# GpSimd takes two of the quantising copies, weights and a bias row move, one product is split: a post-norm decoder layer on eight cores

## Chip, cores and metric

The program runs on the eight cores of one Trainium2 chip. Each core works on 8 of the 64 sequences (512 of the 4096 rows), with no exchange between cores. The metric is the device time of one execution in microseconds, which is that of the slowest core; of several runs the median is taken. Engines are named as in the profile: PE is TensorE (matmul), DVE VectorE, ACT ScalarE, POOL GpSimd, and SP the engine that issues the DMAs.

## What is computed

One decoder layer with three sublayers, each followed by a layer norm: an attention whose mask leaves every key equally weighted (so it comes down to a mean over the 64 keys), a cross attention with 8 heads of 8 channels and rotary positions over 256 columns, and a feed-forward part with quantised activations and ternary weights. In short, with the biases and gains of the inputs:

```
x = layernorm(x + mean_over_keys(x Wv) Wo + bo)
x = layernorm(x + xattn(x, ctx))              # softmax(q k / sqrt 8) v, then Wo
def bitlinear(x, w, b):                       # per row
    xn = x * rsqrt(mean(x*x) + eps)
    s  = 127 / max|xn|
    xq = clip(round(xn * s), -128, 127) / s
    wq = clip(round(w / mean|w|), -1, 1) * mean|w|
    return xq @ wq.T + b
h = gelu(silu(bitlinear(x, w1, b1)))          # 256 -> 1024
h = layernorm_affine(h, ln_g, ln_b)
x = layernorm(x + bitlinear(h, w2, b2))       # 1024 -> 256
```

## The kernel before

A core's 512 rows are four tiles (0 to 3) of 128 rows by 256 columns. Every engine has one instruction stream, written out by hand in the order in which the calls stand at the end of that engine's block; each instruction waits on named semaphores, and everything behind a waiting instruction waits with it. Nothing reorders the streams.

In attention, scores of two heads and batches at a time go to PSUM, ACT takes exponentials of 128x1024 (32 of them), and PE weighs the values. Into this stretch the rest of a tile's attention is woven, three steps later than its scores: `turn_o` (PE) turns the weighed values, `scale_o` (DVE) divides by the sums, `turn_back` (PE) turns them back, `keep_rows` (ACT) copies them out of PSUM, `project_out` (PE) multiplies by Wo, and `second_sum` (DVE, its first instruction at line 1184) adds bias and residual and makes the statistics. All of these share one PSUM bank, `misc`, so PE's next `turn_o` waits for the `second_sum` of the tile before. `power2` (POOL, 424) makes the inverse deviation of a row, `second_norm` (DVE, 1198 to 1214) normalises and quantises the tile to `xq`, `split_u` (POOL, 363 and 367) splits a scale into three parts, `add_b2` (POOL, 431) adds the last bias to the tile's residual, `turn_tokens` (PE, 811) and `keep_tokens` (DVE, 1220) turn `xq`. POOL's order for each tile is `power2`, `split_u`, `add_b2`; b2 itself comes as one row spread to 128 partitions, sent by SP behind b1's nine rows (line 312).

The weights are rounded on POOL (`round_weights`, 437, four quarters of 128x1024) and brought to -1, 0, 1 on DVE (`hold_weights`, 1165 and 1168, one pair for each quarter).

In the feed-forward part, `up` (PE, 827 and 829) multiplies a tile by w1 in two halves of 512 columns, `silu` and `gelu` (ACT) follow, `hidden_mean` and `hidden_power` (POOL) make a row's mean and inverse deviation, `sum_deviations` (ACT) its variance, `centre_hidden` (DVE, 1243) and `hidden_norm` (DVE, 1251, then the maximum at 1254) apply the norm, `hidden_multiplier` (DVE) makes the quantiser's factor, and `quantise_hidden` writes the row rounded to f16, in two halves on DVE (1269) for tiles 0, 1 and 3, and in one instruction on ACT (586) for tile 2. `turn_hidden` (PE, 844) turns these, `keep_hidden` (ACT, 579) copies them out of PSUM, `down` (PE, 859) multiplies by w2. Then come the third sum, its statistics, the power on POOL and the last norm.

## Time and profile before

| | us |
|---|---|
| median of 3 runs | 112.11 (111.91 to 112.54) |
| the profiled execution | 108.18 |
| span of its slowest core, core 4 | 106.4 |
| spans of all cores | 103.0 to 106.4 |
| busy on core 4: PE / DVE / ACT / POOL | 81.0 / 68.9 / 74.2 / 53.5 |

A span runs from a core's first to its last instruction. The busy times are means over stages which are bound by different engines, so they don't tell what bounds the program. A timeline row gives start, duration, engine, line, operation, output and inputs, shapes, and in brackets how long the engine idled before it and what ended that.

### The profile page before, as it was taken

The page shows a single profiled execution, that of the slowest core. Times are in us where ns is not written, and L with a number is a line of the kernel's source. Part 1 is how long each engine was busy: PE and PEld are TensorE (multiplying, and loading weights), DVE is VectorE, ACT ScalarE, POOL GpSimd, SP SyncE. Part 2 cuts the span into 40 slices and gives each one's busy share as a digit, 9 for nine tenths or more (in the row PEclk, how much of TensorE's full clock was granted, in tenths as well). Part 3 has the DMA queues.
Part 4 walks back from the last instruction along what each step waited for, and adds up shares of the span by engine and source line. Part 5 has one row for each costly group of instructions (what it writes and reads, how often), then busy time and mean ns, then how long its engine had stood idle before and what let it go on. Part 6 is the DMA issues. An engine that isn't in the chain of part 4 may idle for free.

```text
span 106.4 us, 2112 instructions; the slowest of 8 cores (103.0 to 106.4 us)
## 1 busy us (share of the span) xinstructions
PE 81.0 (76%) x702; PEld 52.0 (49%) x702; DVE 68.9 (65%) x203; ACT 74.2 (70%) x113; POOL 53.5 (50%) x115
## 2 busy tenths in 40 slices
PE   4979999987678888889799896889967217976200
PEld 4967898874334435354355334157524114755100
DVE  1010839956998922077864199907899999999920
ACT  5001035958799998996989985059997999898240
POOL 7802268551569899313400545262550278576760
PEclk9997699999999999999999999655999855579955
DMA  1999933314831132321111810000000000000033
GB/s 47 224 195 271 408 123 103 92 51 99 346 102 36 45 79 74 105 58 23 3 12 40 359 40 0 6 0 0 3 0 0 0 0 0 0 0 0 6 102 102
DMA packets 8654, 8.39 MB, mean 79 GB/s; under 512 B 2241, under 2 KB 7362, under 8 KB 8386
## 3 DMA queue, kind: packets, MB, share of 16 engines
q1 hardware_dynamic: 8642, 8.23, 25.5%
q8 instruction: 7, 0.11, 0.6%
q14 instruction: 5, 0.04, 0.2%
HBM read 5.59 MB, written 0.52 MB: 57 GB/s over the span
## 4 chain that ended last, share of the span: by engine, by line
DVE 34%; PE 19%; SPq 14%; POOL 10%; DMA 10%; issue 8%; DVEq 1%; ACT 0%; POOLq 0%
SPq L297 7%; DMA b_s<-b 6%; SPq L311 5%; DVE w_raw L1251 5%; DVE toph L1254 5%; DMA bo_row<-bo_attn 4%; DVE hz L1243 4%; PE score L703 3%; PE score L694 3%; POOL k_full L341 2%; PE score L829 2%; DVE y L1283 2%; DVE stats L1288 2%; PE misc L694 1%; DVE shared L1269 1%
## 5 line engine op out<-in xcount | busy, mean ns | idle before, releaser
L525 ACT ACTIVATE probs<-score 128x1024 f32<-128x1024 f32 x32 | 31.2, 1041 | 2.4 <-PE score L744 2.2
L761 PE MATMUL pv<-probs,v_cols 128*32 128x256 f32 x256 | 17.1, 385 | 3.4 <-ACT o_raw L531 1.9
L761 PEld LDWEIGHTS pv<-probs,v_cols 128*32 128x32 f32 x256 | 7.0, 109 | 9.9 <-ACT probs L525 4.2
L661 PE MATMUL score<-ones_mean 128*128 128x128 f32 x52 | 10.5, 354 | 1.5 <-DVE mean_block L1305 1.5
L661 PEld LDWEIGHTS score<-ones_mean 128*128 128x128 f32 x52 | 9.5, 261 | 2.4 <-DVE mean_block L1305 1.5
L403 POOL TENSOR_TENSOR rstd<-var,minus_half 128x1 f32<-128x1 f32 x7 | 3.8, 550 | 6.5 <-DVE var L1052 6.3
L744 PE MATMUL score<-q_stack,k_stack 32*128 32x256 f16 x128 | 6.6, 273 | 0.6 <-issue 0.6
L424 POOL TENSOR_TENSOR rstd<-var,minus_half 128x2 f32<-128x2 f32 x4 | 2.8, 705 | 7.8 <-DVE var L1192 7.8
L431 POOL TENSOR_TENSOR tokens<-tokens,b_s 128x256 f32<-128x256 f32 x4 | 2.9, 724 | 7.2 <-DMA b_s<-b 7.2
L1184 DVE SCALAR_TENSOR_TENSOR y<-misc,bo_col,tokens 128x256 f32<-128x256 f32 x4 | 1.9, 481 | 6.2 <-PE misc L786 6.2
L844 PE MATMUL score<-eye,shared 128*128 128x128 f16 x24 | 2.5, 248 | 4.5 <-DVE shared L1269 3.1
L829 PE MATMUL score<-ternary,xq_t 128*128 128x512 f16 x16 | 5.7, 443 | 0.0
L337 POOL TENSOR_TENSOR x_s<-x_s,bo_attn_s 128x256 f32<-128x256 f32 x4 | 3.0, 782 | 5.2 <-ACT bo_attn_s L596 4.1
L505 ACT COPY v_cols<-score 128x128 f32<-128x128 f32 x8 | 1.8, 279 | 5.3 <-PE score L710 5.3
L341 POOL TENSOR_TENSOR k_full<-k_rot 128x256 f32<-128x256 f32 x4 | 3.9, 974 | 2.5 <-DVE k_rot L1072 2.5
L1251 DVE SCALAR_TENSOR_TENSOR w_raw<-hz,rstdh,ln_b_s 128x1024 f32<-128x1024 f32 x4 | 5.1, 1276 | 0.0
L1243 DVE SCALAR_TENSOR_TENSOR hz<-w_raw,mean_h,ln_g_s 128x1024 f32<-128x1024 f32 x4 | 5.0, 1275 | 0.0
L549 ACT ACTIVATE w_raw<-score,scale 128x1024 f32<-128x1024 f32 x4 | 4.5, 1117 | 0.8 <-PE score L829 0.8
L1254 DVE TENSOR_REDUCE toph<-w_raw 128x1 f32<-128x1024 f32 x4 | 4.9, 1220 | 0.1
L774 PE MATMUL misc<-vo_w_s,o_raw 128*128 128x72 f32 x32 | 4.4, 279 | 0.6 <-DVE y L1184 0.3
L536 ACT COPY o_rows<-misc 128x256 f32<-128x256 f32 x4 | 1.5, 368 | 4.8 <-PE misc L781 4.8
L596 ACT COPY bo_attn_s<-score 128x256 f32<-128x256 f32 x1 | 0.4, 372 | 6.3 <-PE score L970 6.3
(175 smaller groups left out, 215.6 us busy)
## 6 DMA issues: line engine op xcount, KB each, us to landing
w_raw<-w1t SPq DMA_DIRECT2D x1, 1024.0 KB, 10.5
k_stack<-k_parts SPq DMA_DIRECT2D x16, 64.0 KB, 2.0
q_stack<-q_parts SPq DMA_DIRECT2D x16, 64.0 KB, 2.3
w_raw<-w2t SPq DMA_DIRECT2D x1, 1024.0 KB, 6.6
attn_w_s<-attn_w SPq DMA_DIRECT2D x2, 256.0 KB, 5.2
ln_g_s<-ln_g SPq DMA_DIRECT2D x1, 512.0 KB, 7.3
ln_b_s<-ln_b SPq DMA_DIRECT2D x1, 512.0 KB, 9.5
out<-x SPq DMA_DIRECT2D x4, 128.0 KB, 2.4
```

Of the source, the lines that this page charges most:

```text
L297: sp.dma_start(stack[s::SLOTS, :, :], parts[t][:, part, :]).then_inc(stacked[t], 16)
L311: sp.dma_start(b1_rows[row:row + 1, :], b1_parts[:, row % PARTS, :]).then_inc(b1_spread, 16)
L341: nc.gpsimd.tensor_tensor(k_full[t][:, :], k_rot[0][t % 2][:, :], k_rot[1][t % 2][:, :], ALU.add).then_inc(k_summed, 1)
L525: nc.scalar.activation(probs[n % RING][:, :, :], score[n % SCORE_PAIRS][:, :, :], ACT.Exp, scale=SCALE).then_inc(exped, 1)
L549: nc.scalar.activation(hidden[t], pair[:, :, :].rearrange("p a n -> p (a n)"), ACT.Silu, scale=scale1[:, t:t + 1]).then_inc(silu_made, 1)
L661: nc.tensor.matmul(bank[:, 0:P], ones_mean[:, :], ones_mean[:, :], start=True, stop=True)
L744: last = nc.tensor.matmul(bank, k_stack[t][rows, j, keys], q_stack[t][rows, j, :], start=True, stop=True)
L761: last = nc.tensor.matmul(pv[ROWS * i:ROWS * i + ROWS, j // 2, :], v_cols[t][:, half, QUAD * j + i, :], weights, start=(half == 0 and j % ...
L829: last = nc.tensor.matmul(pair[:, half, :], xq_t[t][:, m, :], w1q[:, m, columns], start=False, stop=(m == 1))
L1243: nc.vector.scalar_tensor_tensor(hz[t % 2][:, :], hidden[t], mean_h[:, t:t + 1], ln_g_s[:, :], ALU.subtract, ALU.mult).then_inc(hz_made, 1)
L1251: nc.vector.scalar_tensor_tensor(hy[t], hz[t % 2][:, :], rstdh[:, t:t + 1], ln_b_s[:, :], ALU.mult, ALU.add).then_inc(hy_made, 1)
L1254: nc.vector.tensor_reduce(toph[:, t:t + 1], hy[t], AX.X, ALU.max, apply_absolute_value=True).then_inc(toph_made, 1)
```

## The change

Five edits, all of order or engine:

- The copies that quantise tiles 0 and 1 (`quantise_hidden`) move from DVE to POOL, with a semaphore of their own; PE's `turn_hidden` waits for that one. On POOL they stand behind `hidden_power(1)` and behind `hidden_mean(3)`.
- POOL's `add_b2` of tile 3 moves from between `hidden_mean(2)` and `hidden_mean(3)` to ahead of the first of these copies.
- `hold_weights` for three of the four quarters moves on DVE from behind `second_norm(0)` and later places to ahead of `second_sum(0)`; the fourth stands behind `second_sum(1)`. `second_norm(2)` moves ahead of `keep_tokens(1)`.
- SP sends b2's row behind b1, in the middle of attention, and no longer behind b1's nine rows.
- On PE, `up(1)` is split: the first half of its columns, then `turn_back(3)`, then the second half.

```diff
-        act_gq_made, last_gq_t_kept = sem("act_gq_made"), sem("last_gq_t_kept")
+        act_gq_made, pool_gq_made, last_gq_t_kept = sem("act_gq_made"), sem("pool_gq_made"), sem("last_gq_t_kept")
...
                     sp.dma_start(b1_s[:, :], b1).then_inc(b1_loaded, 16)
+                    sp.dma_start(b2_s[:, :], b2.partition_broadcast(P)).then_inc(b2_loaded, 16)
...
                 sp.dma_start(b1_rows[row:row + 1, :], b1_parts[:, row % PARTS, :]).then_inc(b1_spread, 16)
-            sp.dma_start(b2_s[:, :], b2.partition_broadcast(P)).then_inc(b2_loaded, 16)
...
+            def quantise_hidden(t):
+                pool.wait_ge(mulh_made, t + 1)
+                for half in range(2):
+                    at = slice(INNER // 2 * half, INNER // 2 * half + INNER // 2)
+                    nc.gpsimd.tensor_scalar(gq[t][:, at], hy[t][:, at], mulh[:, t:t + 1], ROUND16, ALU.mult,
+                                            ALU.add).then_inc(pool_gq_made, 1)
...
             hidden_power(1)
+            add_b2(TILES - 1)
+            quantise_hidden(0)
             hidden_mean(2)
-            add_b2(TILES - 1)
             hidden_mean(3)
+            quantise_hidden(1)
             hidden_power(2)
...
+            def up_half(t, half):
+                pair = score[(2, 0, 1, 2)[t]]
+                columns = slice(512 * half, 512 * half + 512)
+                nc.tensor.matmul(pair[:, half, :], u_t[t][:, :], b1_rows[:, columns], start=True, stop=False)
+                for m in range(2):
+                    last = nc.tensor.matmul(pair[:, half, :], xq_t[t][:, m, :], w1q[:, m, columns], start=False,
+                                            stop=(m == 1))
+                if half == 1:
+                    last.then_inc(up_made, 1)
...
+                    elif t < QUANTISED_BY_ACT:
+                        pe.wait_ge(pool_gq_made, 2 * t + half + 1)
                     else:
-                        pe.wait_ge(gq_made, 2 * (t - int(t > QUANTISED_BY_ACT)) + half + 1)
+                        pe.wait_ge(gq_made, half + 1)
...
             turn_o(last)
-            up(1)
+            prepare_up(1)
+            up_half(1, 0)
             turn_back(last)
+            up_half(1, 1)
             project_out(last)
...
             if_wild(dve, dve_wild, 2, lambda: largest_scores(2), calm)
+            hold_weights(0, 0)
+            hold_weights(0, 1)
+            hold_weights(1, 0)
             second_sum(0)
             scale_o(1)
             second_norm(0)
             if_wild(dve, dve_wild, 3, lambda: largest_scores(3), calm)
-            hold_weights(0, 0)
             second_sum(1)
+            hold_weights(1, 1)
             keep_tokens(0)
-            hold_weights(0, 1)
             scale_o(2)
             second_norm(1)
-            hold_weights(1, 0)
-            hold_weights(1, 1)
             second_sum(2)
+            second_norm(2)
             keep_tokens(1)
             last = TILES - 1
             scale_o(last)
-            second_norm(2)
             second_sum(last)
...
             hidden_multiplier(0)
-            quantise_hidden(0)
             hidden_norm(1)
             hidden_multiplier(1)
-            quantise_hidden(1)
             centre_hidden(2)
```

VectorE's stream behind the branch after `scale_o(0)`, before (the branch's last row, then `second_sum(0)`: `y` is its sum, the rows under it its statistics):

```order
L239 UNCONDITIONAL_BRANCH
L1184 SCALAR_TENSOR_TENSOR y<-misc,bo_col,tokens 128x256
L1046 BN_STATS stats<-y 128x6
L1048 BN_AGGR mv<-stats 128x2
L1052 TENSOR_SCALAR var<-mv 128x1
```

and in the changed kernel (`ternary` is the held weight, `w_raw` the rounded one; `second_sum(0)` is now at line 1203):

```order
L239 UNCONDITIONAL_BRANCH
L1184 TENSOR_SCALAR ternary<-w_raw 128x1024
L1187 TENSOR_SCALAR ternary<-ternary 128x1024
L1184 TENSOR_SCALAR ternary<-w_raw 128x1024
L1187 TENSOR_SCALAR ternary<-ternary 128x1024
L1184 TENSOR_SCALAR ternary<-w_raw 128x1024
L1187 TENSOR_SCALAR ternary<-ternary 128x1024
L1203 SCALAR_TENSOR_TENSOR y<-misc,bo_col,tokens 128x256
L1065 BN_STATS stats<-y 128x6
L1067 BN_AGGR mv<-stats 128x2
```

Three pairs of holding instructions now stand ahead of the sum for which TensorE's next `turn_o` waits.

GpSimd's stream in the feed-forward part, the difference (`varh` and `rstdh` are `hidden_power`, `neg_mean` and `mean_h` are `hidden_mean`, `tokens` is `add_b2`, `shared` the quantised rows, `w_raw` the rows of the hidden layer):

```order
 L391 TENSOR_SCALAR varh<-devh 128x1
 L403 TENSOR_TENSOR rstdh<-varh,minus_half 128x1
+L438 TENSOR_TENSOR tokens<-tokens,b_s 128x256
+L415 TENSOR_SCALAR shared<-w_raw,mulh 128x512 x2
 L383 TENSOR_SCALAR neg_mean<-sumh 128x1
 L385 TENSOR_SCALAR mean_h<-sumh 128x1
-L431 TENSOR_TENSOR tokens<-tokens,b_s 128x256
 L383 TENSOR_SCALAR neg_mean<-sumh 128x1
 L385 TENSOR_SCALAR mean_h<-sumh 128x1
+L415 TENSOR_SCALAR shared<-w_raw,mulh 128x512 x2
 L391 TENSOR_SCALAR varh<-devh 128x1
 L403 TENSOR_TENSOR rstdh<-varh,minus_half 128x1
```

Tile 0's copies now stand ahead of the means of tiles 2 and 3, and tile 1's ahead of the powers of tiles 2 and 3.

## Rows read from the trace of the kernel before

**Rows 1.** Cores: span and mean granted clock of TensorE.

```profile
core 1: 103.2 us, clock 0.912
...
core 2: 104.4 us, clock 0.942
...
core 4: 106.4 us, clock 0.880
```

**Rows 2.** Chain that ended last, core 4: start, duration, what it was.

```profile
52.98 6.21 DMA b_s<-b
```

**Rows 3.** Timeline of core 4, GpSimd and VectorE: start, duration, instruction, idling before.

```profile
59.33 0.73 POOL L431 TENSOR_TENSOR tokens<-tokens,b_s 128x256 f32<-128x256 f32 x1 [7.22 <-DMA b_s<-b]
...
60.76 0.41 DVE L1198 TENSOR_SCALAR tokens<-y,mv,rstd 128x256 f32<-128x256 f32 x1 [3.63 <-POOL rstd L424]
```

**Rows 4.** Timeline of core 7, VectorE, the same place and tile 3's scaling.

```profile
60.40 0.41 DVE L1198 TENSOR_SCALAR tokens<-y,mv,rstd 128x256 f32<-128x256 f32 x1 [2.03 <-POOL rstd L424]
...
66.92 0.36 DVE L1173 RECIPROCAL inv_sums<-misc 128x32 f32<-128x32 f32 x1 [0.41 <-PE misc L774]
```

**Rows 5.** Timeline of core 4, SP's queue: tile 1's q parts.

```profile
28.00 2.48 SPq L297 DMA_DIRECT2D q_stack<-q_parts  x4
```

**Rows 6.** Timeline of core 4, VectorE, 41 to 52 us: scaling, sums, one hold.

```profile
41.64 0.42 DVE L1176 TENSOR_TENSOR o_time<-misc,inv_sums 128x256 f32<-128x256 f32 x1
45.70 0.48 DVE L1184 SCALAR_TENSOR_TENSOR y<-misc,bo_col,tokens 128x256 f32<-128x256 f32 x1 [3.64 <-PE misc L786]
...
50.89 0.69 DVE L1165 TENSOR_SCALAR ternary<-w_raw 128x1024 f16<-128x1024 f32 x1 [0.67 <-issue]
51.62 0.43 DVE L1168 TENSOR_SCALAR ternary<-ternary 128x1024 f16<-128x1024 f16 x1
51.96 0.48 DVE L1184 SCALAR_TENSOR_TENSOR y<-misc,bo_col,tokens 128x256 f32<-128x256 f32 x1
```

**Rows 7.** Timelines of core 4, GpSimd, TensorE and ScalarE, 39 to 49 us.

```profile
39.04 4.40 POOL L437 TENSOR_SCALAR w_raw<-w_raw,w_inv 128x1024 f32<-128x1024 f32 x4
...
46.33 1.08 PE L774 MATMUL misc<-vo_w_s,o_raw 128*128 128x72 f32 x8 [0.33 <-DVE y L1184]
...
48.77 1.02 ACT L525 ACTIVATE probs<-score 128x1024 f32<-128x1024 f32 x1 [0.81 <-PE score L744]
```

**Rows 8.** Timelines of core 2, VectorE and TensorE, behind attention.

```profile
67.68 0.42 DVE L1176 TENSOR_TENSOR o_time<-misc,inv_sums 128x256 f32<-128x256 f32 x1
...
68.04 0.38 PE L827 MATMUL score<-b_rows,u_t 9*128 9x512 bf16 x1
...
68.80 0.38 PE L781 MATMUL misc<-vo_w_s,o_time 128*128 128x128 f32 x2
69.64 0.70 PE L786 MATMUL misc<-o_rows,vo_w_s 128*128 128x256 f32 x2 [0.46 <-ACT o_rows L536]
```

**Rows 9.** Timelines of core 1, GpSimd and VectorE at 55 us.

```profile
55.53 0.75 POOL L431 TENSOR_TENSOR tokens<-tokens,b_s 128x256 f32<-128x256 f32 x1 [3.44 <-DMA b_s<-b]
...
55.73 0.84 DVE L1168 TENSOR_SCALAR ternary<-ternary 128x1024 f16<-128x1024 f16 x1
```

**Rows 10.** Timeline of core 4, GpSimd: tile 2's sum of k.

```profile
30.55 1.62 POOL L341 TENSOR_TENSOR k_full<-k_rot 128x256 f32<-128x256 f32 x1 [0.81 <-DVE k_rot L1072]
```

**Rows 11.** Timeline of core 4, VectorE in the hidden rows.

```profile
83.01 0.88 DVE L1269 TENSOR_SCALAR shared<-w_raw,mulh 128x512 f16<-128x512 f32 x2
83.81 1.28 DVE L1251 SCALAR_TENSOR_TENSOR w_raw<-hz,rstdh,ln_b_s 128x1024 f32<-128x1024 f32 x1
...
87.56 2.47 DVE L1243 SCALAR_TENSOR_TENSOR hz<-w_raw,mean_h,ln_g_s 128x1024 f32<-128x1024 f32 x2
89.95 1.28 DVE L1251 SCALAR_TENSOR_TENSOR w_raw<-hz,rstdh,ln_b_s 128x1024 f32<-128x1024 f32 x1
```

**Rows 12.** Groups of instructions: busy time, mean ns, idling before.

```profile
L403 POOL TENSOR_TENSOR rstd<-var,minus_half 128x1 f32<-128x1 f32 x7 | 3.8, 550 | 6.5 <-DVE var L1052 6.3
```

**Rows 13.** Timeline of core 4, ScalarE: tile 2's quantising.

```profile
92.90 1.24 ACT L586 ACTIVATE shared<-w_raw,plus_round,mulh 128x1024 f16<-128x1024 f32 x1 [0.43 <-DVE mulh L1263]
```

More of the change, by code:

```diff
@@ L815, in up, with prepare_up @@
             def up(t):
-                pair = score[(2, 0, 1, 2)[t]]
+                prepare_up(t)
+                up_half(t, 0)
+                up_half(t, 1)
+            def prepare_up(t):
                 after(pe, xq_t_kept, t + 1)
@@ L824, in up @@
                     pe.wait_ge(silu_made, 1)
-                for half in range(2):
-                    columns = slice(512 * half, 512 * half + 512)
-                    nc.tensor.matmul(pair[:, half, :], u_t[t][:, :], b1_rows[:, columns], start=True, stop=False)
-                    for m in range(2):
-                        last = nc.tensor.matmul(pair[:, half, :], xq_t[t][:, m, :], w1q[:, m, columns], start=False,
-                                                stop=(m == 1))
-                last.then_inc(up_made, 1)
+            def up_half(t, half):
[7 more added lines that the diff above has]
+                    last.then_inc(up_made, 1)
             def turn_hidden(t):
```

## The prediction

> **What bounds the kernel now.** I read the spans of the eight cores first [rows 1]: core 4 ends at 106.4 us, core 2 at 104.4, core 1 at 103.2. The time of a run is that of its slowest core, so the first question is what core 4 does that the others don't. The chain of waits answers: after attention it runs through one transfer, b2's row, issued at 52.98 and landing 6.21 us later [rows 2]. GpSimd stands 7.22 us before the addition of b2 to tile 0, and the power that tile 1's norm needs is queued behind that addition; VectorE then waits 3.63 us [rows 3]. The same view of core 7 shows 2.03 us of that wait, and yet VectorE idles another 0.41 us for TensorE a little later [rows 4]. So a wait of up to about 2.4 us is covered by the end of attention, and only a longer one moves the end. From the hidden rows on (77 us), VectorE has no gap until the last product, and ScalarE waits 0.43 us for VectorE before it quantises tile 2 [rows 13]. In attention the exponentials on ScalarE set the pace, with one stall of 0.81 us which comes from VectorE by way of TensorE [rows 7].
>
> **The change part by part.**
>
> *b2's row sent sooner.* It now goes out behind b1, in the stretch in which SP waits for tile 1's q until 28.00 [rows 5]. Its issue is covered by that wait, and even with the landing time of before it is there by 28.00 + 6.21 = 34.2, well ahead of its use behind 50. What covers a late landing of the q parts behind it is the same slack; I take nothing. The wait on GpSimd goes. Worth on the slowest core: at least 106.4 - 104.4 = 2.0 us, since core 2 then ends last; 106.4 - 103.2 = 3.2 against core 1, where the wait was hidden [rows 1].
>
> *Weights held sooner.* Three of the four pairs of holding instructions now stand between tile 0's scaled output and tile 0's second sum. VectorE is free there: scaling ends at 41.64 + 0.42 = 42.06 and the sum starts at 45.70, after 3.64 us of idling [rows 6]. The branch costs 0.67 us, as before the hold at 50.89, and one pair takes 51.96 - 50.89 = 1.07 us, so without hindrance the sum starts at 42.06 + 0.67 + 3 x 1.07 = 45.94, which is 0.24 late. But GpSimd still rounds the last quarter of the weights, until 39.04 + 4.40 = 43.44 [rows 7]. What an instruction of this kind does beside a running one of GpSimd stands on core 1: the second holding instruction, 0.43 us otherwise [rows 6], took 0.84 and ended 0.29 after GpSimd's addition, which ran from 55.53 to 56.28 [rows 9]. So the first hold does its work from 43.44 on; less the 0.14 of start-up that it has behind it, the sum starts at 43.44 - 0.14 + 3.21 = 46.51, or 0.81 late. TensorE waits for exactly this sum before the next turning (0.33 us of idling at 46.33), and ScalarE's 0.81 us of idling at 48.77 hangs on TensorE [rows 7]; no cover is left, so all of attention shifts. Bounds +0.24 and +1.0; I take +0.8. What it removes from VectorE later lay in time in which cores 2 and 7 wait for TensorE anyway: nothing. Moving tile 2's norm ahead of tile 1's kept tokens costs nothing for the same reason.
>
> *First product split.* On core 2 the second half of tile 1's first product starts at 68.04 and the turning back only at 68.80, though VectorE's scaling was over at 67.68 + 0.42 = 68.10 [rows 8]. The turning back can start at 68.2, 0.6 sooner. The projection, however, then stands behind the second half: 68.2 + 0.38 + 0.76 = 69.34 against 69.64. Gain 0.3 us; bounds 0 (if the half is slower than that) and 0.6.
>
> *Quantising on GpSimd.* VectorE loses two pairs of copies; the row after the first pair starts 0.80 us after it, so 1.60 us [rows 11]. ScalarE had only 0.43 us to spare [rows 13], and its sums of squares lead to the powers that end the program: at most 0.43 us can reach the end. On GpSimd no such copy is in the trace. A rounding of 1024 columns takes 4.40/4 = 1.10 us [rows 7], so a half takes 0.55 to 0.6 and a tile 1.2 (estimate). GpSimd does not read freely beside VectorE: its sum of tile 2's k, 128x256, took 1.62 us [rows 10] against 0.73 for an addition of the same size [rows 3], beside two-input instructions of VectorE. Tile 0's copies come free when the last row operation of tile 1 starts; they wait for it, and then run beside the maximum, which reads one input: no cost. Tile 1's copies come free just as the two centring instructions start, which last 2.47 us together [rows 11]. These now end at 87.56 - 1.60 + 2.47 = 88.43; the copies follow to 89.63, and behind them in GpSimd's order stands tile 2's power, 0.55 us plus the small instruction ahead of it and two handovers, together 0.8 [rows 12]. So tile 2's row operation starts at 90.45, where it started at 89.95 before [rows 11]: the 1.6 us turn into a loss of 0.5. The addition of b2 to tile 3, moved ahead of the copies, meets the second centring and can hold up the row operation behind it by some 0.5 more. Bounds -0.43 and +1.2; I take +0.6.
>
> The Trainium skill (SBUF — State Buffer, Who interferes with whom) says that VectorE and GpSimd share one pair of ports as an exclusive lock, and that whichever instruction issues first keeps it for its whole length. Core 1 agrees (0.84 for 0.43), the sum of k does not quite: GpSimd issued first there and was still the one stretched. By the page the first half of tile 1's copies gets in between the two centrings and the delay would be 0.85 in place of 0.5; by the row it is 0.5.
>
> **Sum.** On a core that b2 doesn't hold: +0.8 - 0.3 + 0.6 = +1.1 us. On core 4 the wait goes besides. In the profiled execution core 2 would end last, at 104.4 + 1.1 = 105.5; with the 1.8 us that lie around the span (108.18 - 106.4) that is 107.3 against 108.18, 0.9 less. The median of the timed runs is 112.11, 3.9 above the profiled execution, and no view shows which core is slowest there. I take the worth of b2's wait between the two bounds, nearer to the unhindered core: 2.7. So -2.7 + 1.1 = -1.6, and 110.5 us.
>
> **Rivals.**
> 1. *The two engines hardly collide.* Then the hold costs 0.24, the hidden rows gain ScalarE's 0.43, and the split gains 0.3: -0.5 in place of +1.1, and 112.11 - 2.7 - 0.5 = 108.9. For it: four roundings of GpSimd run at 1.10 us each beside small VectorE work. Against it: rows 9 and 10.
> 2. *Slower: in the timed runs no core is held by b2.* The mechanism is the cover of 2.4 us at the end of attention; where every core's wait is shorter than that, as on core 7, b2's part is worth nothing and the +1.1 stays: 113.2. For it: one core of eight had a longer wait. Against it: that one sets the time, and runs of 112 us are longer, not shorter, than the profiled one. It decides as soon as no core's VectorE waits over 2.4 us there.
> 3. *Gains and losses cancel.* b2 is worth its lower bound, 2.0, and the copies cost their upper one, 1.2: 0.8 - 0.3 + 1.2 - 2.0 = -0.3, and 111.8. For it: the maximum over eight cores hides most of what one core gains.
>
> **How the numbers follow.** What differs by under 0.5% (0.56 us) can't be told from no change here. Forecast 0.50, with a range of its own from 109.4 to 111.7 (0.42 of it faster, 0.08 within the bound); rival 1 0.17, faster; rival 2 0.20 (0.18 slower, 0.02 within); rival 3 0.13 (0.01 faster, 0.10 within, 0.02 slower). Together faster 0.60, same 0.20, slower 0.20. The range reaches into rivals 1 and 2, from 108.6 to 113.0.
>
> **What would show each step.** b2: GpSimd's first addition of b2 starts right behind the split of u, with no wait for a transfer, and the spans of the eight cores lie closer together. Hold: tile 0's second sum starts 4.4 us or more after its scaling's end (3.64 before), the first hold takes over 1 us, and ScalarE's stall near 48.8 grows to some 1.6; if the stall stays at 0.8 or 1.0 the collision is wrong. Split: ScalarE's last copy of rows 0.6 us sooner, tile 3's sum only 0.3. Quantising: GpSimd's second pair of copies ends over 2.5 us after VectorE's multiplier of tile 1, and VectorE idles before tile 2's row operation; if VectorE runs through there, the collision is wrong. The prediction is wrong as a whole if cores without a wait for b2 don't become slower from scaling to end, or if the slowest core was not one held by b2.

## The result, and the profile after

The changed kernel took 111.92 us as the median of 12 runs (110.66 to 113.15). The kernel before, run beside it, took 111.64 (107.23 to 112.84). The ratio is 1.029 with an interval of 1.020 to 1.038: slower by 2 to 4%, where 110.5 us and faster was forecast. The ratio leaves out disturbed runs of both kernels, the medians take in all.

Spans and granted clock of three cores of the profiled execution (111.31 us), against [rows 1]:

```profile
core 0: 109.0 us, clock 0.905
core 1: 102.7 us, clock 0.946
...
core 5: 109.5 us, clock 0.879
```

Core 1 is even shorter than it was, cores 0 and 5 are longer than any core of before (103.0 to 106.4). So the change is looked for twice: in what every core does, and in what singles out the late ones. Every core first. GpSimd on core 1 of the changed kernel (start, duration, instruction, idling before):

```profile
50.23 0.74 POOL L438 TENSOR_TENSOR tokens<-tokens,b_s 128x256 f32<-128x256 f32 x1
...
78.30 2.44 POOL L415 TENSOR_SCALAR shared<-w_raw,mulh 128x512 f16<-128x512 f32 x2 [0.37 <-DVE mulh L1282]
...
82.64 2.57 POOL L415 TENSOR_SCALAR shared<-w_raw,mulh 128x512 f16<-128x512 f32 x2
...
85.57 0.55 POOL L403 TENSOR_TENSOR rstdh<-varh,minus_half 128x1 f32<-128x1 f32 x1
```

b2's addition no longer waits (7.22 us on core 4 of before, [rows 3]). Each pair of quantising copies takes about 2.5 us, and tile 1's pair delays the power behind it. VectorE on the same core:

```profile
39.73 0.42 DVE L1195 TENSOR_TENSOR o_time<-misc,inv_sums 128x256 f32<-128x256 f32 x1
41.05 1.02 DVE L1184 TENSOR_SCALAR ternary<-w_raw 128x1024 f16<-128x1024 f32 x1 [0.90 <-POOL w_raw L444]
...
44.58 0.48 DVE L1203 SCALAR_TENSOR_TENSOR y<-misc,bo_col,tokens 128x256 f32<-128x256 f32 x1
...
64.96 0.42 DVE L1195 TENSOR_TENSOR o_time<-misc,inv_sums 128x256 f32<-128x256 f32 x1
67.20 0.48 DVE L1203 SCALAR_TENSOR_TENSOR y<-misc,bo_col,tokens 128x256 f32<-128x256 f32 x1 [1.82 <-PE misc L795]
...
81.21 2.65 DVE L1262 SCALAR_TENSOR_TENSOR hz<-w_raw,mean_h,ln_g_s 128x1024 f32<-128x1024 f32 x2 [0.17 <-POOL mean_h L385]
86.15 1.28 DVE L1270 SCALAR_TENSOR_TENSOR w_raw<-hz,rstdh,ln_b_s 128x1024 f32<-128x1024 f32 x1 [2.29 <-POOL rstdh L403]
```

Three things can be read off. Tile 0's sum starts 4.85 us behind its scaling (4.06 in [rows 6]), with a first hold of 1.02 us. Tile 3's sum follows its scaling by 2.24 us; on core 2 of before it was 70.38 - 67.68 = 2.70 ([rows 8] have the scaling). And VectorE, which ran through in [rows 11], now idles 2.29 us before tile 2's row operation. ScalarE, to be held against the 0.81 us of [rows 7]:

```profile
47.65 1.02 ACT L534 ACTIVATE probs<-score 128x1024 f32<-128x1024 f32 x1 [1.60 <-PE score L753]
```

Now the late cores. TensorE of cores 1 and 0 at the same place of the program:

```profile
45.20 1.08 PE L783 MATMUL misc<-vo_w_s,o_raw 128*128 128x72 f32 x8 [1.12 <-DVE y L1203]
46.22 1.07 PE L770 MATMUL pv<-probs,v_cols 128*32 128x256 f32 x16
```

```profile
50.40 1.72 PE L783 MATMUL misc<-vo_w_s,o_raw 128*128 128x72 f32 x8 [1.16 <-DVE y L1203]
52.05 1.94 PE L770 MATMUL pv<-probs,v_cols 128*32 128x256 f32 x16
```

Nearly the same idling for VectorE's late sum, and on core 0 the next matmuls take nearly twice as long. The windows around it (busy time of PE, PEld, DVE, ACT and POOL, then the granted clock), core 1 and then core 0:

```profile
45.00:49.00 4.00, 3.80 (x54) 2.21 (x58) 3.56 (x15) 2.40 (x5) 0.78 (x2) 1.00 0.13 4
```

```profile
50.00:54.00 4.00, 3.60 (x28) 2.23 (x32) 3.08 (x11) 1.21 (x2) 0.71 (x1) 0.58 0.13 8
```

On core 0 the clock fell to the lower level, 1.2 GHz, and from y(0) to y(1) it took 1.5 us longer than core 1. Core 5 has another trouble, on ScalarE:

```profile
33.82 1.06 ACT L550 ACTIVATE abs_dump<-w_raw 128x1024 f32<-128x1024 f32 x1 [1.42 <-DMA w_raw<-w2t]
...
39.37 1.03 ACT L534 ACTIVATE probs<-score 128x1024 f32<-128x1024 f32 x1 [1.26 <-PE score L753]
```

w2t, the second weight, landed 8.3 us behind its issue there (5.0 to 7.2 in the trace before). The sum of its absolute values stands among ScalarE's exponentials, which wait with it.

### The profile page after: what moved, and what is told of

It reads as the page before. It is cut to its first block, busy times and chain, and to the rows that moved or that the text cites. A ratio compares the mean times of both kernels' runs of the same rounds, so it can differ in the third digit from the quotient of the medians.

```text
span 109.5 us, 2112 instructions; the slowest of 8 cores (102.7 to 109.5 us)
## 1 busy us (share of the span) xinstructions
PE 80.5 (73%) x702; PEld 51.8 (47%) x702; DVE 67.6 (62%) x199; ACT 74.9 (68%) x113; POOL 59.0 (54%) x119
## 4 chain that ended last, share of the span: by engine, by line
PE 23%; DVE 21%; ACT 15%; DMA 12%; POOL 11%; issue 9%; SPq 4%; POOLq 0%; DVEq 0%; ACTq 0%
DMA w_raw<-w2t 8%; PE pv L770 7%; DMA bo_row<-bo_attn 4%; POOL w_raw L444 4%; ACT w_raw L563 3%; PE misc L783 3%; ACT w_raw L558 3%; PE score L712 2%; DVE w_raw L1270 2%; PE misc L726 2%; ACT L563 2%; POOL shared L415 2%; DVE toph L1273 2%; SPq L297 2%; ACT probs L534 2%
## 5 line engine op out<-in xcount | busy, mean ns | idle before, releaser
L770 PE MATMUL pv<-probs,v_cols 128*32 128x256 f32 x256 | 18.0, 400 | 4.9 <-ACT o_raw L540 3.5
L1089 DVE SCALAR_TENSOR_TENSOR q_rot<-misc,qk_w_s,rope_s 128x256 f32<-128x256 f32 x4 | 1.9, 480 | 5.5 <-PE misc L726 5.5
L391 POOL TENSOR_SCALAR varh<-devh 128x1 f32<-128x1 f32 x4 | 4.8, 1191 | 1.0 <-ACT abs_dump L568 0.7
L550 ACT ACTIVATE abs_dump<-w_raw 128x1024 f32<-128x1024 f32 x4 | 4.3, 1064 | 1.4 <-DMA w_raw<-w2t 1.4
L415 POOL TENSOR_SCALAR shared<-w_raw,mulh 128x512 f16<-128x512 f32 x4 | 4.8, 1206 | 0.6 <-DVE mulh L1282 0.4
L444 POOL TENSOR_SCALAR w_raw<-w_raw,w_inv 128x1024 f32<-128x1024 f32 x4 | 4.4, 1118 | 1.4 <-DVE w_inv L1178 1.4
L363 POOL TENSOR_SCALAR u_parts<-u_col 128x3 bf16<-128x3 f32 x3 | 0.7, 228 | 8.2 <-DVE u_col L1231 8.2
L726 PE MATMUL misc<-tokens,qk_w_s 128*128 128x256 f32 x16 | 5.0, 444 | 0.0
```

The costliest lines, as they stand in the source:

```text
L391: nc.gpsimd.tensor_scalar(varh[:, t:t + 1], devh[:, t:t + 1], 1.0 / INNER, EPS, ALU.mult, ALU.add).then_inc(varh_made, 1)
L415: nc.gpsimd.tensor_scalar(gq[t][:, at], hy[t][:, at], mulh[:, t:t + 1], ROUND16, ALU.mult, ALU.add).then_inc(pool_gq_made, 1)
L444: nc.gpsimd.tensor_scalar(raw, raw, w_inv[:, i:i + 1], ROUND32, ALU.mult, ALU.add).then_inc(w_round, 1)
L726: last = nc.tensor.matmul(misc[:, DIM * i:DIM * i + DIM], w, tokens[t][:, :], start=True, stop=True)
L770: last = nc.tensor.matmul(pv[ROWS * i:ROWS * i + ROWS, j // 2, :], v_cols[t][:, half, QUAD * j + i, :], weights, start=(half == 0 and j % ...
```

## Experiments

Theory W: the loss is in what the change does on every core (holds and copies) and in TensorE's clock; theory C or Q: b2's row, sent early, is in the way of w2t or of the q parts. Each group of runs shared one chip with the kernel before. Since a core's first rotation of q starts anywhere from 13.0 to 19.4 us over all traces, with the same instructions ahead of it, two measures are given. One is the span, as difference to the kernel before on the same chip (with its standard error), for the mean and for the slowest of the eight cores: over all timed runs, and for the mean also over the kept runs, those that the ratio takes in. The other is the length of two stages in the trace, counted from instruction starts, which don't contain the start: scaling of tile 0 to hz(0) ("attention", median of eight cores) and hz(0) to the end. Here o_time(t) is tile t's scaling, y(t) its second sum, hz(0) the first centring of the hidden rows; the weight step is the factor that the rounding of the weights waits for. The ratio is blank where too few runs were kept.

| kernel | ratio, 95% interval | mean span, us | kept runs alone | slowest core | attention | to the end |
|---|---|---|---|---|---|---|
| before | | | | | 32.47 | 29.06 |
| row early alone | 1.006 (1.000 to 1.011) | -0.09 ± 0.18 | +0.43 ± 0.28 | -0.7 | 32.43 | 29.12 |
| holds alone | 1.010 (1.003 to 1.017) | +0.38 ± 0.23 | +0.84 ± 0.30 | -0.2 | 33.25 | 28.99 |
| copies alone | 1.010 (1.004 to 1.017) | +0.91 ± 0.25 | +1.21 ± 0.22 | +0.5 | 32.45 | 30.14 |
| split alone | 0.990 (0.978 to 1.003) | -0.64 ± 0.24 | -0.87 ± 0.43 | -1.3 | 31.98 | 29.00 |
| changed kernel again | 1.026 (1.014 to 1.038) | +1.45 ± 0.29 | +2.16 ± 0.20 | +1.4 | 32.65 | 30.19 |
| fourth hold moved too | | +2.82 ± 0.31 | +2.7, one run | +3.8 | 34.50 | 30.18 |
| split, row ahead of b1's rows | 0.992 (0.983 to 1.001) | -0.79 ± 0.24 | -0.33 ± 0.25 | -1.3 | 31.98 | 29.09 |
| the same, tile 0 on GpSimd | 0.990 (0.974 to 1.006) | -1.10 ± 0.32 | -0.84 ± 0.27 | -1.9 | 31.98 | 29.17 |
| row early, four times | 1.119 (1.110 to 1.129) | +9.8 ± 1.0 | +10.3 ± 1.4 | +11.2 | 32.44 | 29.38 |
| changed, holds back | | +1.08 ± 0.43 | -0.2, one run | +2.0 | 31.98 | 30.12 |
| changed, copies back | 1.018 (1.007 to 1.029) | +0.52 ± 0.30 | +0.96 ± 0.50 | +1.2 | 32.78 | 28.99 |
| tile 0 on GpSimd, again | 0.997 (0.989 to 1.005) | -0.72 ± 0.29 | -0.60 ± 0.23 | -1.0 | 31.98 | 29.24 |
| changed, row ahead of b1's rows | 1.016 (1.010 to 1.022) | +1.46 ± 0.20 | +1.69 ± 0.18 | +1.4 | 32.78 | 29.94 |
| changed kernel, third time | 1.024 (1.013 to 1.034) | +1.62 ± 0.26 | +1.78 ± 0.26 | +2.6 | 32.77 | 30.09 |
| split, row early | | -0.02 ± 0.21 | +0.01 ± 0.16 | +1.5 | 31.98 | 29.19 |
| split, row ahead, again | 1.002 (0.998 to 1.006) | -0.22 ± 0.19 | +0.02 ± 0.17 | -0.2 | 31.98 | 28.89 |

**The four parts, one at a time.** Each is the kernel before with one piece of the change's diff.

*b2's row early alone* (SP: `sp.dma_start(b2_s...)` behind b1).

> The kernel before with one part of the change alone: b2's row is sent right behind b1, nothing else moves. Theory W (the change loses in its waits and its GpSimd copies, the early row itself is a gain): no core's add_b2 waits for b2's transfer any more, the start of o_time(0) to the start of hz(0) is 32.4 us on all eight cores (in the trace before it is 32.4 on seven and 35.6 on core 4), and the time is 1 to 3 us below the kernel before, 105 to 107.5 against its 107 to 108.6. Rival C (the row competes with w2t, which lands later: 5.1 to 8.3 us behind its issue in the trace after, 5.0 to 7.2 in the trace before): w2t takes 7 us or more on at least three cores, the weight step stands more than 24 us behind the first q_rot on two or three of them (23.0 to 23.5 undisturbed), and the time is no better than the kernel before or up to 2 us worse.

The wait went on all eight cores (attention 32.43 to 32.48), and yet the run is no faster, so theory W's 1 to 3 us are missed. Theory C's signs all came: on core 7 w2t took 11.0 us, and ScalarE stood for it:

```profile
36.64 1.06 ACT L541 ACTIVATE abs_dump<-w_raw 128x1024 f32<-128x1024 f32 x1 [4.11 <-DMA w_raw<-w2t]
```

Four cores had w2t at 7 us or more, and two a weight step more than 24 us behind the first rotation. This doesn't say that the row did it: with the split alone, where the row goes late, it was three cores and three.

*Holds alone* (DVE: three `hold_weights` ahead of `second_sum(0)`).

> The kernel before with the holds alone moved ahead of second_sum(0) (and second_norm(2) ahead of keep_tokens(1)). Theory W: y(0) starts 4.5 to 4.9 us behind o_time(0) instead of 4.06, ScalarE's stall ahead of the exponentials becomes 1.3 to 1.6 us instead of 0.81, TensorE idles 0.8 to 1.2 us ahead of tile 1's sums instead of 0.33, and on a core or two its granted clock then falls to 0.5 for some 3 us as on cores 0 and 6 of the trace after; o_time(0) to hz(0) is 32.8 to 33.3 us on most cores free of b2's wait and about 34.5 to 35 where the clock falls; the time is 1 to 3 us above the kernel before. Rival H (the clock's fall on cores 0 and 6 had another cause, a hold costs its own delay and no more): 32.8 to 33.3 on all cores that b2 doesn't hold, no stretch at 0.5 there, and the time is 0.5 to 0.8 us above.

y(0) stands 4.85 to 4.88 us behind the scaling on six cores, 4.53 on two, where the rounding on GpSimd began half a microsecond sooner and was over when the first hold ran (0.69 us). ScalarE's stall on core 3:

```profile
50.06 1.02 ACT L525 ACTIVATE probs<-score 128x1024 f32<-128x1024 f32 x1 [1.62 <-PE score L744]
```

Attention is 0.8 or 0.5 us longer on each core that b2 doesn't hold. No clock fell, which speaks for H in this one trace. b2 held two cores, by 1.0 and 2.7 us.

*Copies alone* (`quantise_hidden(0)` and `(1)` on GpSimd, with `add_b2(3)` ahead).

> The kernel before with the quantising of tiles 0 and 1 alone given to GpSimd. Theory W: hz(0) to the end is 29.7 to 30.2 us on every core (28.7 to 29.6 in the trace before), each GpSimd copy of 512 columns takes 1.2 us, VectorE waits about 2.3 us for rstdh(2), and the time is 0.9 to 1.1 us above the kernel before. Rival Q (the copies took 1.2 us only because of what else was moved, GpSimd's list behind add_b2(3) and the DMAs of this stage): copies of 0.6 to 0.9 us, the wait for rstdh(2) under 1.2 us, and the time within 0.4 us of the kernel before.

Theory W: the median core is 1.1 us longer behind hz(0), with 2.29 us of VectorE's idling on seven cores and 1.50 on core 3. But 1.2 us is no copy's duration. The view of the copies' line on core 1 of the changed kernel (shortest, median, longest in ns):

```profile
L415 POOL TENSOR_SCALAR shared<-w_raw,mulh x4: 692/1174/1787, 78.3 to 84.5; 128x512 f16<-128x512 f32 x4
```

By their overlaps with VectorE in two traces, halves beside a maximum or nothing take 0.69 us, halves that meet a running two-input operation 1.66 to 1.79: they stand until it ends. On core 3 of this run the first half of tile 1 got in between the two centrings. The view of the centrings' line there, and on core 1:

```profile
L1254 DVE SCALAR_TENSOR_TENSOR hz<-w_raw,mean_h,ln_g_s x4: 1264/1302/1707, 77.2 to 87.2; 128x1024 f32<-128x1024 f32 x4
```

```profile
L1254 DVE SCALAR_TENSOR_TENSOR hz<-w_raw,mean_h,ln_g_s x4: 1262/1284/1285, 74.0 to 84.1; 128x1024 f32<-128x1024 f32 x4
```

There VectorE took 1.71 us for 1.28. So whichever is second waits. Which one that is follows from the small instruction ahead of the copies in GpSimd's list, tile 3's mean. On core 1 of the changed kernel, and then on core 3 of this run:

```profile
81.28 1.26 POOL L385 TENSOR_SCALAR mean_h<-sumh 128x1 f32<-128x1 f32 x1
82.64 2.57 POOL L415 TENSOR_SCALAR shared<-w_raw,mulh 128x512 f16<-128x512 f32 x2
```

```profile
86.00 0.19 POOL L385 TENSOR_SCALAR mean_h<-sumh 128x1 f32<-128x1 f32 x1
86.29 3.17 POOL L415 TENSOR_SCALAR shared<-w_raw,mulh 128x512 f16<-128x512 f32 x2
```

On core 1 GpSimd's mean stood until the first centring was over (1.26 us for 0.19), and the copy was issued 0.06 us behind VectorE's second centring. On core 3 the mean was through at once, and the copy stood waiting when the first centring ended. Of the 56 cores in the seven traces with both copies on GpSimd, 51 are like core 1 and five like core 3: in these five the copy went ahead of the second centring each time, and tile 2's row operation comes 0.5 us later than before and not 1.0.

*Split alone* (PE: `up_half(1, 0)`, `turn_back(3)`, `up_half(1, 1)`).

> The kernel before with tile 1's first product alone split around the turning back. Theory W: o_time(3) to y(3) is 2.24 us on cores that b2 doesn't hold instead of 2.70, so o_time(0) to hz(0) is 32.0 instead of 32.4; the time is 0.2 to 0.5 us below the kernel before, less where the core that b2 holds sets it, since there y(3) waits for VectorE. Rival S (the second half, now behind the turning back, makes tile 1's silu late by as much as the split gains): 32.4 stays and the time is within 0.2 us of the kernel before.

The gain is 0.47 us of attention on all cores but one, which b2 holds; rival S falls. In the total the interval, 0.978 to 1.003, doesn't tell it from no change.

**The whole again, one part more, and two versions with the row elsewhere.**

> The changed kernel once more, beside the next kernels. Over all timed runs the spans of the eight cores averaged 105.75 us in the kernel before (31 runs), 105.66 with b2's row early, 106.13 with the holds moved, 106.66 with the quantising on GpSimd and 105.11 with the split alone; the sum of these four differences is +0.6 us. Theory W: whole is more than the parts, since holds and early row together let TensorE's clock fall on a core or two (2 of 8 in the trace after, 0 of 8 with the holds alone): mean span 106.6 to 107.1, so +0.9 to +1.3, and the slowest core 109.5 to 110.5. Rival A (the parts add up): mean span 106.2 to 106.5, slowest core 108.7 to 109.4, no core whose clock falls to 0.5 between y(0) and y(1).

Nearer to theory W: +1.45 us mean, a little over its +0.9 to +1.3, and one core whose clock fell. The surplus over the sum of the parts is smaller than it looks, since the stages add up: holds +0.5 to +0.8, split -0.47, copies +1.05 make +1.1 to +1.4 without any interplay; it is the spans of the single parts, with their standard errors of 0.2, that were low. Over the kept runs the four parts add up to +1.6 us, where the whole has +2.2 and, in its third run, +1.8.

*Fourth hold moved too* (`hold_weights(1, 1)` ahead of `second_sum(0)` as well).

> The changed kernel with the fourth hold, too, ahead of second_sum(0) (it stood behind second_sum(1)). Theory W: each hold is a pair of 0.69 and 0.43 us, so y(0) stands 5.6 to 5.9 us behind o_time(0), TensorE idles 1.9 to 2.2 us ahead of tile 1's sums instead of 0.8 to 1.16, and with that the granted clock falls to 0.5 behind it on nearly all cores (six or more of eight), where it fell on two of eight with an idle of 1.12 to 1.16 and on none of four with 0.80; y(0) to y(1) becomes 6.5 us or more there. Rival H (the fall has nothing to do with this idle): at most two cores of eight, y(0) to y(1) stays near 5.4 on the others.

TensorE idled 1.85 to 2.20 us, and the clock fell on five cores of eight, one fewer than theory W asked, far more than H. Core 7, TensorE, and its window from 48 us on:

```profile
46.41 1.08 PE L783 MATMUL misc<-vo_w_s,o_raw 128*128 128x72 f32 x8 [2.18 <-DVE y L1203]
47.43 1.93 PE L770 MATMUL pv<-probs,v_cols 128*32 128x256 f32 x16
```

```profile
48.00:50.00 2.00, 2.00 (x25) 0.55 (x18) 1.76 (x8) 0.06 (x1) 0.38 (x1) 0.50 0.12 3
```

Over all traces: with an idle of 0.33 us at this place no core of 88 shows the longer stretch behind it, with 0.79 to 1.16 us 6 of 48 do, with 1.85 to 2.20 us 5 of 8. The six are in four of the six traces with three holds moved. By these counts the moved holds make the fall possible, and a longer idling makes it likelier; what decides on a single core isn't shown.

*Split, and the row ahead of b1's nine rows.*

```diff
+            sp.dma_start(b2_s[:, :], b2.partition_broadcast(P)).then_inc(b2_loaded, 16)
             for row in range(PARTS * PARTS):
```

> The kernel before with the split, and with b2's row sent ahead of the nine rows of b1 instead of behind them, so some 6 us sooner and with w2t landed long before. Theory C (the early row's gain was eaten by a later w2t): no core is held by b2, w2t lands as in the kernel before (5 to 7.5 us behind its issue), o_time(0) to hz(0) is 32.0 us on all cores, the mean span is 104.8 to 105.0 (105.11 with the split alone) and the slowest core 107.0 to 107.6 (107.79). Rival N (b2's wait costs nothing on the average): mean span and slowest core as with the split alone, 105.1 and 107.8, or later where the nine rows of b1, sent 0.45 us later, hold tile 0's first product.

Attention 31.97 to 31.98 us on all cores: six microseconds sooner is enough for b2. Mean span and slowest core lie 0.15 and 0.0 us from the split alone as differences to before, so b2's wait is worth little on the average. The spans themselves, 104.73 and 107.28 us, are nearer theory C's, but the kernel before was shorter on this chip, too; by the differences theory N is nearer.

*The same with tile 0 alone on GpSimd.*

> The kernel of the run before this one, and GpSimd quantises tile 0 alone; VectorE quantises tile 1 again, and add_b2(3) stays ahead of the copies. Theory P (it is the copy of tile 1, 2.5 us in GpSimd's list ahead of tile 2's variance, that makes rstdh(2) late): VectorE's wait for rstdh(2) is under 0.5 us, hz(0) to the end 28.2 to 28.8 us where it was 29.0 with VectorE and 30.1 with GpSimd for both, mean span 0.2 to 0.8 us under the kernel without it. Rival R (any copy on GpSimd stands in the way, since it stands still beside VectorE's operations with two inputs): hz(0) to the end 29.2 to 29.8, mean span 0.2 to 0.8 us over it.

VectorE's wait shrank from 2.29 to 0.44 us (core 4), as theory P said of tile 1's copies:

```profile
87.52 1.28 DVE L1269 SCALAR_TENSOR_TENSOR w_raw<-hz,rstdh,ln_b_s 128x1024 f32<-128x1024 f32 x1 [0.44 <-POOL rstdh L403]
```

Tile 2's row operation comes 0.35 us sooner than with both tiles on VectorE, but the end doesn't: 29.17 us. So theory P had the wait right and the end wrong (28.2 to 28.8); what VectorE gives there doesn't reach the end. Run again:

> The version with the split, b2's row ahead of b1's nine rows and tile 0 alone quantised on GpSimd, once more to narrow its interval: mean span 104.2 to 104.8 us, slowest core 106.3 to 107.3, the time 1 to 2% below the kernel before by theories C, N and P alike; a mean span over 105.1 would say that the run of six was lucky.

0.997 (0.989 to 1.005): this version is not told from the kernel before, where 1 to 2% were expected, and no version here beats it beyond its interval. It does lie clear of the changed kernel's 1.024 to 1.029.

**What an early row can do to the queue** (three more sends of b2 behind the first, into rows nobody reads).

> The kernel with b2's row early alone, and behind b1 the row is sent four times (128 KB each, the three more into rows that nobody reads), so the transfer under suspicion is four times as large; add_b2(0) waits for all four. Theory C (what is sent behind w2t makes w2t land later): w2t's mean time from issue to landing over the eight cores, 6.3 us where b2 isn't sent there (48 cores of six traces, 5.0 to 7.9) and 6.7 where it is sent once (32 cores of four traces), becomes 7.5 to 9 us, the first weight step stands over 24 us behind the first q_rot on four cores or more, and the mean span is 0.5 to 2 us above the 105.66 of the row sent once. Rival N (w2t's landing varies by the start of the eight cores alone): 6.2 to 6.9 us, two cores or fewer over 24 us, mean span 105.3 to 106.0.

Both theories miss: w2t lands as ever (5.2 to 8.6 us, mean 6.7), and yet the kernel is 12% slower. On core 4, counted from the first rotation of q, b1 lands at 14.4 us, the four rows at 16.7, 20.0, 23.8 and 27.0, and tile 1's q parts, sent behind them, at 27.9, where 16.7 is usual; on the clock of the rows that is 44.41 us. TensorE waits for these parts with tile 1's scores, ScalarE with the exponentials:

```profile
44.50 0.62 PE L747 MATMUL score<-q_stack,k_stack 32*128 32x256 f16 x8 [8.50 <-issue]
```

```profile
45.15 1.02 ACT L528 ACTIVATE probs<-score 128x1024 f32<-128x1024 f32 x1 [8.55 <-PE score L747]
```

So these transfers landed in the order in which they were sent, and a row of 128 KB can stand 3 us in SP's queue. The Trainium skill (DMA: Bandwidth & Descriptors, Queues, rings and completion order) says that each DMA engine takes one issuer's descriptors in order but that completion is not in order in general. The traces agree: on core 4 of before the first of tile 1's q parts, issued at 28.00, landed at 30.36, ahead of w2t, issued at 24.04 and landed at 30.65, and so it is on 40 of 144 cores.

**One part put back.**

> The changed kernel with the holds (and second_norm(2)) back in their places of before. Theory W (moved holds cost the changed kernel more than the 0.4 us of mean span that they cost alone, by the fall of TensorE's clock on some cores): mean span 105.8 to 106.2 us against 106.9 of the changed kernel, no core with the clock at 0.5 between y(0) and y(1), o_time(0) to hz(0) 32.0 us on all cores. Rival A (the parts add up, 0.4 for the holds): mean span 106.4 to 106.7.

> The changed kernel with VectorE quantising tiles 0 and 1 again. Theory W (the GpSimd copies cost 1.0 us at the end of every core, whatever stands ahead): hz(0) to the end 29.0 to 29.3 us instead of 30.1, mean span 105.7 to 106.1 against 106.9. Rival D (part of it is hidden under what the holds and the early row cost): mean span 106.3 or more.

By stages both say what theory W says: without the holds attention is 31.98 us on all eight cores and no clock falls; without the copies the end is 28.99 us. By spans the first is inconclusive (+1.08 ± 0.43 over all runs, one kept run; one core of the trace with w2t at 7.5 us and a late weight step), the second is 0.9 to 1.1 under the changed kernel.

**Two pairs that differ in the row's place alone.**

> The changed kernel, but b2's row is sent ahead of b1's nine rows, where neither w2t nor q_stack(1) is in the queue with it. Theory Q (the early row stands in the queue ahead of q_stack(1), which lands 1.0 us later for it, 18.0 against 17.0 us behind the first q_rot, and on cores where w2t is late too this delays the scores of tile 1): mean span 0.5 to 1.0 us under the changed kernel of the same call, q_stack(1) at 16.7 to 17.3. Rival N (1 us of slack covers the row): mean span within 0.3 us of it.

> The changed kernel as it is, the other half of the pair: by every theory a mean span 1.1 to 1.7 us above the kernel before, q_stack(1) landing 17.7 to 18.4 us behind the first q_rot, the clock at 0.5 between y(0) and y(1) on one or two of eight cores.

> The kernel before with the split and with b2's row where the changed kernel sends it. Theory Q: mean span 0.4 to 1.0 us over the next kernel's, and with it near the kernel before (-0.3 to +0.3 us). Rival N: mean span within 0.25 us of the next kernel's, so 0.5 to 1.0 us under the kernel before.

> The kernel before with the split and with b2's row ahead of b1's nine rows, the other half of the second pair: by every theory a mean span 0.6 to 1.1 us under the kernel before, o_time(0) to hz(0) 32.0 us on all cores, q_stack(1) landing 16.7 to 17.3 us behind the first q_rot.

The mean span differs by 0.16 ± 0.24 and 0.20 ± 0.17 us: rival N. The slowest core differs by 1.2 ± 0.6 and 1.7 ± 0.6 us over all runs, which neither theory had, but over the kept runs by 0.55 ± 0.49 and 0.69 ± 0.67, which is not clear of noise. The medians are 110.93 against 109.34, and 109.78 against 107.96. Other expectations were missed: the two versions with the split lie 0.02 and 0.22 us under the kernel before, where rival N had 0.5 to 1.0 for the first and every theory 0.6 to 1.1 for the second, and in the changed kernel's third run no core's clock fell between y(0) and y(1).

Over all traces but that of the four rows, the q parts of tile 1 land 17.96 us behind the first rotation with the row early (mean of 64 cores) and 16.99 without (72 cores). With w2t landing before 15.5 us the weight step stands at 23.0 either way (median): those cores have room for that microsecond. Where w2t lands after 17 us it stands at 24.5 to 28.8; that is 8 of 64 cores with the early row, 3 of 72 without. From the first rotation to tile 0's scaling, a stage that the table leaves out, it is 27.34 us with the early row and 27.03 without, a difference of 0.31 ± 0.18. Why w2t itself should be late more often, with the row behind it in the queue, stays open; 8 against 3 may yet be chance.

## Why the prediction was wrong

**The step that failed is b2's worth, 2.7 us, and with it the sum.** It was read as a difference between core 4 and the others of one execution, and carried over to the timed runs, of which "no view shows which core is slowest there". The row early alone gave -0.1 ± 0.2 us on the mean, -0.7 ± 0.4 on the slowest core (+0.5 ± 0.3 over the kept runs), and a ratio of 1.006. In the four traces that send the row late and keep it behind b1's rows, b2 holds 5 cores of 32, by 0.6 to 3.2 us; that is 0.33 us on the mean, about what the stage ahead seems to lose by the early row. The slowest core is one of the five in two of these traces; without its wait the next core would end last, 2.0 and 1.3 us sooner. In the other two traces the slowest core is another one. So the wait is worth some 0.8 us on the slowest core there (estimate from four traces), and not 2.7.

The step also put two losses down as one. By the prediction's own cover of 2.4 us, core 4's 3.63 us of waiting would cost 1.2. But from 67 to 74 us TensorE's granted clock on core 4 was 0.51, near the lower level, and the product that took 0.70 us on core 2 [rows 8] took 1.22:

```profile
70.71 1.22 PE L786 MATMUL misc<-o_rows,vo_w_s 128*128 128x256 f32 x2 [0.46 <-ACT o_rows L536]
```

Core 4 was 1.1 us late at tile 3's scaling and lost another 2.1 between that and tile 3's sum (4.79 us against 2.70). Of the five held cores the three that lost 2.7 to 3.2 us had such a fall, with waits of 3.49 to 3.63 us; the two without one, with waits of 2.63 and 3.08, lost 1.0 and 0.6. So the long waits went with a fall of the clock; that the wait brought it on is not shown.

**"What covers a late landing of the q parts behind it is the same slack; I take nothing"** may have failed, too, for the slowest core: 1.2 and 1.7 us by the two pairs over all runs, but not clear of noise over the kept ones. The slack is there on most cores (the q parts come 1 us later and the weight step stays at 23.0); it was read on one core.

**Holds, +0.8 with bounds of 0.24 and 1.0.** Mechanism and size held on the cores where the rounding still ran: first hold 1.02 us, sum 0.8 late, ScalarE's stall 1.60. On about a third of the cores the rounding was over, and it is 0.47. What the step left out is that TensorE idles with it, and that its clock may then fall: 1.5 us more from y(0) to y(1) and 1.1 to 1.6 us more in attention on 6 of 48 cores, beyond the upper bound.

**Split, -0.3 with bounds of 0 and -0.6.** -0.47 on every core that b2 doesn't hold. The term was a little small, inside its bounds. Taking the holds from their later places gave nothing and moving tile 2's norm cost nothing, as said.

**Copies, +0.6 with bounds of -0.43 and +1.2.** +1.05. The step was right in its chain: tile 1's copies follow the second centring, tile 2's power follows them, VectorE waits. It was short in three places that add up to nearly 0.5 us: VectorE's two centrings took 2.65 us instead of 2.47, the copies ended 1.35 instead of 1.2 behind them, and from there to the row operation it was 0.94 instead of 0.8. The addition of b2 to tile 3 cost nothing; in the changed kernel it ran beside the maximum. On the choice between row and page: the Trainium skill (SBUF — State Buffer, Who interferes with whom) lets the second to issue wait for the whole of the other's instruction. The traces agree in both directions (GpSimd 1.79 for 0.69, VectorE 1.71 for 1.28). What the prediction left out is that tile 3's mean stands ahead of the copies and waits for the first centring, so that on 51 of 56 cores the copies weren't there at the boundary. That is its case "by the row", and tile 2's row operation comes 0.98 us later there and not 0.5. On the five cores where the copy did get in between, its case "by the page", it is 0.50 and not 0.85: the first half is then done ahead of the second centring, and only the second half is left behind it. Nor do [rows 10] speak against the page: when GpSimd's sum of k started at 30.55, a normalising instruction of VectorE had been running since 30.40.

**The sum on a core without b2, +1.1,** is what the stages give (+1.1 to +1.4), and the mean span of the changed kernel is 1.45 to 1.62 us up (1.8 to 2.2 over the kept runs). Rival 2 has the direction, but not by its condition: it asked that no core's VectorE waits over 2.4 us, and in each of the four traces with the row late one or two cores do. And it was too small: the slowest core is 1.4 to 2.6 us up over all runs, and the ratios are 2.3 to 2.9%, so a microsecond or more is left that the stages don't give. The clock's fall and the early row can be part of it, but that is not shown: in the trace of the third run no clock fell at the moved holds, and its ratio is still 1.024.

## What to carry to other kernels

The time of eight cores is that of the latest one: before a wait on one core is priced into the time, see in several executions whether that core is the slowest for that reason. A transfer that is moved forward in a queue is also moved ahead of everything sent behind it; count what those transfers have to spare on the latest core. And filling an engine's free time ahead of a result that TensorE waits for costs more than the delay once TensorE's clock falls: look at the granted clock before a core's lost time is put down to a wait alone.

## What the runs showed of the hardware that was not expected

- TensorE's clock fell to the lower level after idling of 0.79 to 1.16 us in an otherwise busy stretch on 6 of 48 cores, and after 1.85 to 2.20 us on 5 of 8, and after 0.33 us at the same place on none of 88; at each fall the matmuls behind it took up to 1.94 us instead of 1.07 and the stretch from y(0) to y(1) became 1.5 us longer.
- One row of 1 KB spread to 128 partitions by all eight cores held SP's queue for 2.3 to 3.8 us when it was sent four times in a row, while w2t, eight times its size, took 5.2 us on the same core.
- A GpSimd copy of 512 columns costs 0.69 us alone and 1.66 to 1.79 us when it meets a two-input operation of VectorE; beside a maximum it costs no more than alone. Where such a copy stood waiting at the boundary between two of VectorE's operations it went first, on five cores of five, and VectorE's took 1.71 us for 1.28; an instruction of one column that met such an operation could wait, too (1.26 us for 0.19).
